# Expert bias loaded at the routing; attention values stored by group and loaded under a semaphore of their own

## What was changed

The values are kept in DRAM as one block for each sequence and group, so that a partition's part of a load is contiguous in DRAM; ScalarE's copy out of PSUM reorders them by group. Their load counts on `v_loaded`, for which the second pass waits, and no longer on `loaded`, for which the first pass waits. The load of the experts' first bias leaves its block between attention and output projection, that block goes, and the load is issued third in the block ahead of the routing.

```diff
--- before.py
+++ after.py
@@ -57,7 +57,7 @@
 INVERSE_STEP = (13, 22, 31, 6)
 SCALE_STEP = (20, 24, 36, 8)
 RUN = SEG * GS // P
-LOADS = 16 * (2 * len(QK_PAIRS) + 1)
+LOADS = 16 * 2 * len(QK_PAIRS)
 
 
 AHEAD = SEQ // SEG
@@ -161,7 +161,7 @@
             return mx_banks[:, 3 * SEG:3 * SEG + 256] if n % 2 and n < AHEAD else acc_ps[:, 0:256]
 
         filled = s.sem("filled")
-        loaded = [s.sem(f"loaded{j}") for j in range(NB)]
+        loaded, v_loaded = ([s.sem(f"{n}{j}") for j in range(NB)] for n in ("loaded", "v_loaded"))
         mx_filled, mx_read = s.sem("mx_filled"), s.sem("mx_read")
         row_max, sh_hi, sh_res, sh_mid, sh_done = (s.sem(n) for n in ("row_max", "sh_hi", "sh_res", "sh_mid", "sh_done"))
         sh_out, sh_in = s.sem("sh_out"), [s.sem(f"sh_in{j}") for j in range(NB)]
@@ -202,9 +202,7 @@
                         sp.dma_start(ka[u][r * HD:(r + 1) * HD],
                                      qk_parts[kp, bass.ds(D + g_ * HD, HD), bass.ds(tok, SEQ)]
                                      ).then_inc(loaded[u], 16)
-                    sp.dma_start(va[u][:, :, 0:HD],
-                                 v_rows[bass.ds(tok, SEQ), bass.ds(g_ * HD, HD)]
-                                 .rearrange("(a p) d -> p a d", p=P)).then_inc(loaded[u], 16)
+                    sp.dma_start(va[u][:, :, 0:HD], v_rows[b_, g_]).then_inc(v_loaded[u], 16)
 
                 def shift(j, u):
                     sp.wait_ge(sh_done, j + 1)
@@ -254,8 +252,8 @@
                         sp.dma_start(qk_parts[part].rearrange("(c p) n -> p c n", p=P)[:, :, bass.ds(n * SEG, SEG)],
                                      buf[:, u]).then_inc(part_stored[u], 16)
                     sp.wait_ge(v_copied, n + 1)
-                    sp.dma_start(v_rows.rearrange("(a p) n -> p a n", p=P)[:, bass.ds(n * 4, 4), :],
-                                 vout[:, u].rearrange("p (a d) -> p a d", d=64)).then_inc(part_stored[u], 16)
+                    sp.dma_start(v_rows[n // AHEAD, :, :, n % AHEAD * 4:n % AHEAD * 4 + 4].rearrange("g p a d -> p g (a d)"),
+                                 vout[:, u].rearrange("p (g n) -> p g n", g=GROUPS)).then_inc(part_stored[u], 16)
 
                 sp.dma_start(w_q, wq.rearrange("(k p) n -> p k n", p=P)).then_inc(w_in, 16)
                 load_x(0)
@@ -353,6 +351,7 @@
                     if jm is not None:
                         pe.wait_ge(loaded[um], LOADS * (jm // NB + 1) if isinstance(jm, int) else LOADS * ((jm + 0) // NB + 1))
                     if je is not None:
+                        pe.wait_ge(v_loaded[ue], 16 * (je // NB + 1))
                         pe.wait_ge(sh_in[ue], 16 * (je // NB + 1))
                     for kind, n, *x in order(jm, je):
                         if kind == "max":
@@ -418,7 +417,8 @@
                         act.wait_ge(part_stored[u], 64 * (n // 2))
                     act.activation(hi[:, u], qk_ps(n), ACT.Copy).then_inc(hi_done, 1)
                     act.wait_ge(v_done, n + 1)
-                    act.activation(vout[:, u], v_ps(n), ACT.Copy).then_inc(v_copied, 1)
+                    act.activation(vout[:, u].rearrange("p (g a d) -> p a g d", g=GROUPS, d=HD),
+                                   v_ps(n).rearrange("p (a g d) -> p a g d", g=GROUPS, d=HD), ACT.Copy).then_inc(v_copied, 1)
                     act.wait_ge(rest_done, n + 1)
                     act.activation(mid[:, u], rest[:, u], ACT.Copy).then_inc(mid_done, 1)
 
@@ -427,6 +427,7 @@
                 act.wait_ge(filled, 1)
                 for u in range(NB):
                     act.wait_ge(loaded[u], LOADS)
+                    act.wait_ge(v_loaded[u], 16)
                 for u in range(2):
                     act.wait_ge(part_stored[u], 64 * AHEAD)
                 for dst, src, done in later:
@@ -2083,7 +2084,7 @@
         return nc.dram_tensor(name, shape, dt).ap()
 
     qk_parts = scratch("qk_parts", (3, D + GROUPS * HD + 64, TOK), BF16)
-    v_rows = scratch("v_rows", (TOK, GROUPS * HD))
+    v_rows = scratch("v_rows", (BATCH, GROUPS, P, SBLK, HD))
     shift_rows = scratch("shift_rows", (3, GS * SBLK, P), BF16)
     ctx_rows = scratch("ctx_rows", (HALVES, P, TOK))
     den_rows, inv_rows = (scratch(n, (NG * QUADS, GS, SEG)) for n in ("den_rows", "inv_rows"))
@@ -2130,10 +2131,6 @@
                     sp.wait_ge(zeroed, 16 * ZEROINGS)
             zero_ctx.close()
             e_b1 = sb("b1", [P, E, F])
-            with nc.Block() as block:
-                @block.sync
-                def _(sp):
-                    sp.dma_start(e_b1[:], eb1.partition_broadcast(P)).then_inc(weights_in, 16)
             out_project_phase(nc, ctx_rows, x_rows, wo, wr, br_sb, ident_f, scores_sb, x1_rows)
             e_w2 = sb("w2", [P, E * FK, D])
             x1_ctx = experts.enter_context(ExitStack())
@@ -2143,6 +2140,7 @@
                 def _(sp):
                     sp.dma_start(x1[:], x1_rows.rearrange("(t p) d -> p t d", p=P)).then_inc(x1_in, 16)
                     sp.dma_start(e_w2[:], ew2.rearrange("e (k p) n -> p (e k) n", p=P)).then_inc(weights_in, 16)
+                    sp.dma_start(e_b1[:], eb1.partition_broadcast(P)).then_inc(weights_in, 16)
             routing_phase(nc, scores_sb, pos_sb, owner_sb, ident_b, before, ones_b, slots_iota, ranks, SLOTS)
             scatter_phase(nc, x1, x1_in, pos_sb, sorted_rows, zeroed, 16 * ZEROINGS)
             x1_ctx.close()
```

## What the kernel has to compute

```python
q = (x @ wq.T).reshape(b, s, NKV, GS, HD)          # 16 heads of width 16, 4 groups
k = (x @ wk.T).reshape(b, s, NKV, HD)
v = (x @ wv.T).reshape(b, s, NKV, HD)
att = jnp.einsum('bsgmd,btgd->bgmst', q, k) / scale
att = jnp.where(causal, -jnp.inf, att)
att = jax.nn.softmax(att, axis=-1)
ctx = jnp.einsum('bgmst,btgd->bsgmd', att, v).reshape(b, s, DIM)
x = _layernorm(x + ctx @ wo.T)
scores = jnp.einsum('bsh,he->bse', x, wr) + br
expert_id = jnp.argmax(scores, axis=-1)             # 8 experts, one for each token
h = jnp.einsum('bsh,ehf->ebsf', x, w1) + b1[:, None, None, :]
h = jax.nn.gelu(h, approximate=False)
y = jnp.einsum('ebsf,efh->ebsh', h, w2) + b2[:, None, None, :]
...
x = _layernorm(x + out)
...
```

## The kernel as it stood

| | us |
|---|---|
| median of three runs | 2866.05 |
| profiled execution, time | 2864.46 |
| its span | 2862.7 |
| attention, from the start to the last context store | 0 to 1093 |
| out projection, first to last instruction | 1097 to 1175 |
| routing on VectorE | 1185.4 to 1196.8 |
| scatter, issued by GpSimd | 1198.6 to 1238.9 |
| first matmul of the experts | 1249.4 |
| landing times, from issue: first bias (4096 KB) | 12.6 |
| x1 (4096 KB) | 15.0 |
| second weight of the experts (8192 KB) | 41.8 |
| share of the span busy: TensorE, VectorE, ScalarE, GpSimd | 77%, 67%, 52%, 39% |

### Profiler output for the unedited kernel

The page is one execution under the profiler, slowest core; times in us unless marked ns, Lnnn a source line. Parts: engine busy times, 40 slices in busy tenths (PEclk is TensorE's granted clock), DMA queues, the critical chain, the costliest instruction groups (busy, mean ns, idle before and its releaser), DMA issues. The chain is left out here.

```text
span 2862.7 us, 35563 instructions
## 1 busy us (share of the span) xinstructions
PE 2202.1 (77%) x10298; PEld 977.4 (34%) x10299; DVE 1932.3 (67%) x2231; ACT 1500.8 (52%) x2619; POOL 1108.7 (39%) x971
## 2 busy tenths in 40 slices
PE   4679999999999985349999345577777878777676
PEld 2323333333333214336666121123232323232334
DVE  2678778687787603412222478999989898989981
ACT  2116766666666782012222247576766666676441
POOL 1101111101111110120000348989788888878640
PEclk7859999999999997679999667678787879797778
DMA  7840033032130005721110672424261525243410
GB/s 155 145 195 9 15 40 42 12 42 38 15 41 15 13 14 187 251 71 31 32 33 29 206 219 59 110 60 126 44 155 44 141 53 132 72 112 82 104 35 15
DMA packets 178368, 228.63 MB, mean 80 GB/s; under 512 B 51991, under 2 KB 110583, under 8 KB 177924
## 3 DMA queue, kind: packets, MB, share of 16 engines
q1 hardware_dynamic: 167306, 200.68, 29.7%
q10 hardware_dynamic: 7826, 17.61, 1.7%
q0 software_dynamic: 3072, 8.39, 0.9%
HBM read 162.53 MB, written 63.95 MB: 79 GB/s over the span
## 5 line engine op out<-in xcount | busy, mean ns | idle before, releaser
L513 DVE TENSOR_REDUCE att_mx<-att_mx_ps 128x1 f32<-128x1024 f32 (+5 forms) x704 | 661.4, 977 | 246.3 <-PE att_mx_ps L304 166.0
L440 ACT ACTIVATE att_prob<-att_st_ps 128x512 f32<-128x512 f32 (+3 forms) x1280 | 600.5, 537 | 319.5 <-PE att_st_ps L334 309.6
L2016 POOL TENSOR_TENSOR ssm_h<-ssm_du_s,ssm_b_sb 128x512 f32<-128x512 f32 x512 | 637.0, 1273 | 187.4 <-DVE ssm_hc L1902 136.0
L1846 DVE TENSOR_TENSOR_SCAN ssm_h<-ssm_decay,ssm_carry,ssm_h 128x512 f32<-128x512 f32 x448 | 549.7, 1270 | 52.6 <-POOL ssm_h L2016 36.5
L1717 ACT ACTIVATE ssm_decay<-ssm_delta_s,ssm_a_neg 128x512 f32<-128x512 f32 x512 | 350.7, 687 | 307.5 <-DVE ssm_h L1846 303.0
L317 PE MATMUL att_mx_ps<-att_ka,att_qa 96*128 96x512 bf16 (+3 forms) x1280 | 371.5, 365 | 80.2 <-DVE att_mx L513 48.6
L334 PE MATMUL att_st_ps<-att_qa,att_ka 99*128 99x512 bf16 (+3 forms) x1280 | 380.6, 353 | 32.9 <-ACT att_prob L440 19.5
L347 PE MATMUL att_acc_ps<-att_prob,att_va 128*32 128x512 f32 (+3 forms) x2560 | 300.8, 542 | 4.1 <-POOL att_prob L466 4.0
L1902 DVE TENSOR_TENSOR ssm_hc<-ssm_h,ssm_c_ps 128x2048 f32<-128x2048 f32 x128 | 290.0, 2265 | 2.1 <-PE ssm_y_ps L1594 1.2
L466 POOL TENSOR_SCALAR_AFFINE_SELECT att_prob<-att_prob 128x512 f32<-128x512 f32 x128 | 81.3, 635 | 480.2 <-ACT att_prob L440 480.2
L334 PEld LDWEIGHTS att_st_ps<-att_qa,att_ka 99*128 99x128 bf16 x1280 | 108.6, 97 | 345.2 <-ACT att_prob L440 242.8
(11 more groups left out here) (224 smaller groups left out, 2696.4 us busy)
## 6 DMA issues: line engine op xcount, KB each, us to landing
ssm_delta_s<-delta_rows SPq DMA_DIRECT2D x128, 256.0 KB, 4.5
ssm_du_s<-du_rows SPq DMA_DIRECT2D x128, 256.0 KB, 6.6
att_qa<-qk_parts SPq DMA_DIRECT2D x48, 256.0 KB, 10.0
moe_w<-in_ew ACTq DMA_DIRECT2D x1, 8192.0 KB, 23.3
moe_w<-in_ew SPq DMA_DIRECT2D x1, 8192.0 KB, 41.8
ssm_b_sb<-b_rows SPq DMA_DIRECT2D x128, 64.0 KB, 3.5
delta_rows<-ssm_delta SPq DMA_DIRECT2D x8, 1024.0 KB, 4.4
du_rows<-ssm_du SPq DMA_DIRECT2D x32, 256.0 KB, 5.0
```

The lines of the kernel that those rows point to most:

```text
L440: act.activation(prob[:, e % PRING, c0:SEG], st_ps[:, e % 3, c0:SEG], ACT.Exp, scale=HD ** -0.5).then_inc(exp_done, 1)
L513: dve.tensor_reduce(mx[:, heads[0]:heads[-1] + 1, i, int(t0 > 0)], src, AX.X, ALU.max).then_inc(mx_read, 1)
L1846: dve.tensor_tensor_scan(h[:, k % RING], decay[:, k % DRING], h[:, k % RING], 0.0 if first else carry[:, k:k + 1], ALU.mult, ALU.add).then ...
L2016: pool.tensor_tensor(h[:, k % RING], du_s[:, c % 2, j], b_sb[:, g], ALU.mult).then_inc(drive_done, 1)
```

## A guess before measuring

Two transfer waits were taken to bound the kernel: unit 0's maxima on the values, the output projection on the bias. Gains of 6 + 9 + 0.7 less a 7 us hold gave about 9 us: 2857 us, 8 in 10 between 2845 and 2870.

## On the chip

Slower: a run takes 0.58% more time than it did.

The change made the kernel slower. The median went from 2866.25 us (2859.22 to 2870.51, seven runs) to 2881.31 us (2871.45 to 2886.72, seven runs), a ratio of 1.0058 with a 95% interval of 1.0044 to 1.0072. The profiled execution has a span of 2878.9 us, against 2862.7 us before.

A forecast was written before the change was run, and what follows sets the result against it.

The forecast's parts named there:

- the size of the hold: Block ahead of the routing: a third load behind 12 MB may hold SyncE 0 to 16 us longer; 7 us taken.
- gains of 16 us: Gains set against the hold: 6 us at the attention's start, 9 us before the output projection, 0.7 us for the dropped block.
- the strongest way to the other side: Ahead of the routing: third issue waits until the second weight is nearly through, 25 us or more; time 2875 us.
- the chance of slower: Whole kernel: slower by over 0.5% had 0.08, within 0.5% 0.61, faster by over 0.5% 0.31.
- the sum: Whole kernel: 6 + 9 + 0.7 - 7, about 9 us faster.
- The attention step: Unit 0's maxima: with the values on their own semaphore, the first pass starts about 60.7 us, not 66.9, about 6 us gained.
- The step for the output projection: Without the bias ahead of its operands, the first matmul comes about 9 us earlier; the block that goes saves 0.7 us.
- The claim that the bias lands ahead of the scatter's end: Bias issued behind the second weight lands 12.6 us after it, about 1218 us, ahead of the scatter's end, costing nothing.

## Looking back

### Why the prediction was wrong

**The main cause.** The change moved the 4 MB load of the experts' first bias to the third place in the block ahead of the routing, in which SyncE had already issued the loads of x1 (the output projection's result, 4 MB) and of the experts' second weight (8 MB). SyncE was held at that third issue for 24.00 us. The block ends on all engines only when SyncE is through (the routing's first operation came 0.44 us after SyncE's last issue ended, here and in the kernel before), so the routing, and with it scatter and experts, started 12.5 us later than before although the load of x1 had been issued 11.5 us earlier. With a third load of only 512 bytes there, and the bias back in its old place, SyncE was held for 23.80 us and the kernel took 2890.43 us, against 2864.13 us without that load; with all the loads kept and the bias issued ahead of the 8 MB, the kernel took 2857.16 us against 2881.31 us. Both show it: the hold belongs to what is ahead in the queue, not to the load that is held.

**The step that failed: the size of the hold.** The prediction said that the third issue may hold SyncE by 0 to 16 us, took 7 us, for which it named no row, and with gains of 16 us came to 2857 us, between 2845 and 2870 us. The hold was 24 us. The sign follows: gains of 16 forecast, less 7, is faster; gains of 9 or so, less 24, is slower. The mechanism was named as the strongest way to the other side, with a hold of 25 us or more and a time of 2875 us. Its hold was within about a microsecond of the measured one, its time 6 us too low because the gains were taken at 16 us, and the chance of slower, 0.08, gave it too little weight.

**What the rows before would have given.** The issue of the second weight ended at 1185.00 us (1176.59 + 8.41), and x1 landed 15.0 us after its issue at 1176.15, so at 1191.15 us: the issue was let go 6.1 us before the load ahead of it had landed. By the same rule a third issue goes 6.1 us before the second weight lands, 1176.59 + 41.8 = 1218.4 us, so at 1212.3 us, a hold of 27.3 us, and the sum becomes slower by about 12 us. This is a rule read from a single case, after the result. The hold was 24.0 us and not 27.3 us because the second weight landed after 38.5 us and not 41.8 us. In the kernel before the scatter ran beside it from 1198.6 us on, in the changed one it began at 1211.0 us, after the weight had landed; that this made the 3.3 us is likely but not shown. The runs bear the 6.1 us out:

| held issue | ended at | load ahead landed at | us ahead of it |
|---|---|---|---|
| before: second weight behind x1 | 1185.00 | 1191.15 | 6.1 |
| after: second weight behind x1 | 1173.42 | 1179.52 | 6.1 |
| after: bias behind the second weight | 1197.47 | 1203.56 | 6.1 |
| bias in the second place, behind x1 | 1175.99 | 1182.03 | 6.0 |
| bias by ScalarE: second weight behind x1, slowed to 24.2 us | 1182.30 | 1188.34 | 6.0 |
| new attention alone: second weight behind x1 | 1187.37 | 1193.47 | 6.1 |
| 512 bytes third: second weight behind x1 | 1186.93 | 1193.05 | 6.1 |

DMA issues after, between 1164 and 1260 us, for the second and third lines of that table:

```profile
moe_w<-in_ew SPq DMA_DIRECT2D x1, 8192.0 KB, 38.5
all_x<-x_rows SPq DMA_DIRECT2D x1, 4096.0 KB, 14.9
moe_b<-in_eb SPq DMA_DIRECT2D x1, 4096.0 KB, 39.8
```

The Trainium skill, page "Perfetto Trace Analysis", section "DMA Instruction — HWDGE (DVE, Sync)", says that the profiled time of a DMA issue runs from the semaphores being satisfied to the sequencer being free for the next instruction, with a wait for the descriptor generator and the generation of its descriptors in it, and without the movement of the data. The traces agree that a long issue is time of the sequencer and not of the transfer: 512 bytes had an issue of 23.80 us.

**The attention step failed too.** It took the median landing time of k's loads, 9.5 us, for that of the last one, and so put the maxima 6 us earlier. DMA issues of the kernel before, first for the last load of k and the last of q alone (51.1 to 51.3 us), then for the first of q (46.0 to 46.3 us):

```profile
att_qa<-qk_parts SPq DMA_DIRECT2D x1, 256.0 KB, 14.2
att_ka<-qk_parts SPq DMA_DIRECT2D x1, 64.0 KB, 14.3
...
att_qa<-qk_parts SPq DMA_DIRECT2D x1, 256.0 KB, 4.4
```

The twelve loads queue behind each other, the first lands after 4.4 us, the last after 14.3 us, at 51.16 + 14.3 = 65.5 us, one microsecond ahead of the values at 51.62 + 15.0 = 66.6 us. That microsecond was all that a semaphore of its own could free. Measured, the first matmul of the maxima runs at 64.69 to 65.60 us in four kernels with the new layout and at 66.88 and 66.89 us in two with the old one. That is 1.3 to 2.2 us, part of it because the loads themselves were issued earlier: counted from the last issue of k, the matmul came after 14.4 to 14.7 us in place of 15.7 us, so 1.0 to 1.4 us are the wait's. With the attention part alone the kernel took 0.9989 of the time before (0.9975 to 1.0003), which isn't shown to differ from nothing.

**The step for the output projection held up to its first matmul.** It said 9 us earlier for the first matmul and 0.7 us for the block that goes, 9.7 us together; from the issue of the last context store to that matmul it took 19.5 us before and 10.2 us after, 9.3 us less. From the issue of the last context store to that of x1's load it takes 84.5 to 84.7 us in the three kernels with the bias ahead of it, and 75.3, 76.0 and 78.3 us in the three without: 6 to 9 us gained. The last, 78.3 us, is the changed kernel's own trace. It gave 3 us of the gain back to TensorE's clock, a term that the prediction did not have. From the first matmul the granted clock stood at 0.50, the lower level of 1.2 GHz, for 6 us, where the kernel before had it for 3 us; the first 32 matmuls, the same work, took 10.14 us in place of 8.65 us, and the two segments from the first matmul on took 21.51 us at a mean granted clock of 0.78 in place of 18.34 us at 0.92. TensorE had been idle just ahead of them for 19.55 us after and 28.82 us before. With the bias issued second it was 20.80 us at 0.80, with the bias issued by ScalarE 18.63 us at 0.90. Why the clock rose later in some of these executions stays open.

**The claim that the bias lands ahead of the scatter's end held.** It landed at 1173.47 + 39.8 = 1213.3 us, and the scatter's last issue is at 1250.5 us.

**The sum.** By durations: 24.0 of hold, less 6 to 9 in the output projection and 1 to 2 in the attention, is 13 to 17 us; the medians differ by 15.1 us. The other differences between the two traces are no part of it: the last context store is issued at 1086.3 to 1094.4 us in the four traces with the new attention and at 1091.7 and 1093.9 us in the two with the old, and from the first gather of the combine stage to the end it takes 1278.9 to 1284.9 us in all six, whose code there is the same. What drives those few microseconds stays open.

**What stays open.** What the queue counts. Behind x1 (4 MB in rows of 1 KB) an issue was held about 8 us, directly behind the bias (4 MB in rows of 32 KB) not at all, which speaks for pieces rather than bytes; no run changed the size of the rows alone. Room behind the bias is not without limit either. In the kernel before, the output projection's loads follow the bias in the queue: four were issued in 0.40 to 0.58 us each, and the fifth was held:

```profile
1099.14 7.00 SPq L599 DMA_DIRECT2D wo_cn<-ctx_rows  x1
```

It was let go at 1106.14 us, 2.7 us before the bias landed (1096.22 + 12.6 = 1108.8 us). The same issue took 6.92 and 6.27 us in the two other kernels with the bias ahead of the projection, and 0.51 us in the three without. So the figure of 6 us is shown only for an issue directly behind a large load of short rows.

### What to carry to other kernels

A DMA issue costs its engine little (0.4 us, here) only while the queue has room: behind a large load of short rows, the next issue waits until the load ahead has all but landed (6 us short of it, here), however small it is, and a block end or anything else that this engine must reach passes the wait to all engines. So read the lengths of the issues as well as the landing times, try the large load of many pieces last (here that took 24 us off the time), and price a load added behind one that was already held at the landing time of that one. A wait on several loads in one queue ends with the last one's landing, not with the median's; taking the last load out of it frees only the distance to the one before.

### What the runs showed of the hardware

- 512 bytes were held 23.80 us at the issue, 4 MB in the same place 24.00 us, behind 4 MB and 8 MB in rows of 1 KB.
- In seven cases the held issue was let go 6.0 or 6.1 us before the load ahead of it, in rows of 1 KB, landed, also when that load was slowed from 14.9 to 24.2 us.
- The 8 MB behind the 4 MB of the bias, in 128 rows of 32 KB, were accepted in 0.43 us. The fifth of the smaller loads behind the same 4 MB was held 7.00 us.
- Two queues share the DMA engines: with the bias on ScalarE's queue beside it, x1 took 24.2 us in place of 14.9 us.
- After an idle of 19.55 us TensorE ran its first 6 us of the output projection at a granted clock of 0.50, after one of 28.82 us its first 3 us; the first 32 matmuls took 10.14 and 8.65 us.
